# A decoder layer on one core: the cross-mixing's first scores moved behind the last attention unit's scaling

**Profile.** The page is one execution under the profiler, slowest core; times in us unless marked ns, Lnnn a source line. Parts: engine busy times, 40 slices in busy tenths (PEclk is TensorE's granted clock), DMA queues, the critical chain, the costliest instruction groups (busy, mean ns, idle before and its releaser), DMA issues.

```text
span 1497.0 us, 23827 instructions
## 1 busy us (share of the span) xinstructions
PE 1362.1 (91%) x6406; PEld 1122.4 (75%) x6407; DVE 939.2 (63%) x1701; ACT 664.3 (44%) x1426; POOL 746.4 (50%) x792
## 2 busy tenths in 40 slices
PE   4978989999999998999999877988999999989996
PEld 3756768778677776877877566777998888879885
DVE  5636767777777776767777658657553334334664
ACT  2335655555554655546556334423223444434221
POOL 1116768777777777867777611030722223322332
PEclk9998999999999999999999989988999999999998
DMA  5237867777777777776774300351633434442453
GB/s 200 101 118 224 245 188 233 222 204 228 207 216 228 201 225 205 220 228 195 226 202 134 97 14 1 64 179 42 249 111 123 134 130 133 160 152 85 153 152 118
DMA packets 145186, 245.03 MB, mean 164 GB/s; under 512 B 35089, under 2 KB 61713, under 8 KB 143730
## 3 DMA queue, kind: packets, MB, share of 16 engines
q1 hardware_dynamic: 88034, 106.39, 23.9%
q0 software_dynamic: 30272, 106.59, 23.0%
q10 hardware_dynamic: 26832, 31.48, 7.0%
HBM read 128.88 MB, written 48.37 MB: 118 GB/s over the span
## 4 chain that ended last, share of the span: by engine, by line
PE 29%; DMA 8%; DVE 6%; ACT 4%; issue 4%; POOL 3%; ACTq 1%; DVEq 0%; POOLq 0%; SPq 0%
PE bank L307 9%; PE bank L308 8%; PE bank L309 8%; DMA rows<-sorted_rows 4%; DMA picked<-sorted_rows,choice_row 4%; POOL pT L721 1%; PE bank L1624 1%; DVE xn L1050 1%; ACT probs L944 1%; DVE stats L1037 1%; DVE xnT L1065 1%; POOL picked L823 1%; PE bank L1582 1%; ACT probs L833 1%; ACT ew L833 0%
## 5 line engine op out<-in xcount | busy, mean ns | idle before, releaser
L721 POOL TENSOR_TENSOR pT<-block_t,pT 128x512 fp32r<-128x512 f32 x256 | 328.2, 1292 | 122.6 <-ACT pT L833 121.8
L887 ACT ACTIVATE probs<-bank,negmax 128x512 f32<-128x512 f32 x256 | 175.9, 687 | 324.4 <-DVE negmax L1135 275.0
L1123 DVE STREAM_TRANSPOSE block_t<-regroup 128x512 f32<-128x512 f32 x256 | 178.9, 699 | 33.5 <-DMA regroup<-probs 33.5
L307 PE MATMUL bank<-ew,xT 128*128 128x352 f32 (+1 forms) x544 | 187.3, 344 | 3.2 <-DVE xT L1348 3.0
L308 PE MATMUL bank<-ew,xT 128*128 128x352 f32 (+1 forms) x544 | 180.5, 332 | 0.0
L309 PE MATMUL bank<-ew,xT 128*128 128x352 f32 (+1 forms) x544 | 180.3, 331 | 0.0
L1135 DVE TENSOR_REDUCE negmax<-bank 128x1 f32<-128x512 f32 x256 | 173.5, 678 | 10.0 <-PE bank L309 9.2
L782 POOL TENSOR_TENSOR ew<-ew_raw,ew 128x1408 f32 (+5 forms) x29 | 65.5, 2281 | 193.4 <-ACT ew L833 193.4
L833 ACT ACTIVATE pT<-block_t 128x512 fp32r<-128x512 f32 x256 | 158.6, 621 | 0.9 <-DVE block_t L1123 0.7
L498 POOL DMA_DIRECT2D regroup<-probs x256 | 127.1, 503 | 29.8 <-ACT probs L887 25.4
L307 PE MATMUL bank<-ckvT,qT 128*128 128x512 f32 x256 | 107.5, 420 | 35.2 <-ACT probs L887 23.3
(11 more groups left out here) (204 smaller groups left out, 3088.0 us busy)
## 6 DMA issues: line engine op xcount, KB each, us to landing
cqT<-cq_latents POOLq DMA_DIRECT2D x30, 1536.0 KB, 9.5
regroup<-probs SPq DMA_DIRECT2D x512, 64.0 KB, 3.1
regroup<-probs ACTq DMA_DIRECT2D x256, 64.0 KB, 3.2
regroup<-probs POOLq DMA_DIRECT2D x256, 64.0 KB, 2.7
inv_row<-inverse_sums SPq DMA_DIRECT2D x64, 256.0 KB, 3.8
sorted_rows<-zero_rows SPq DMA_DIRECT2D x60, 256.0 KB, 6.8
ew_raw<-gate_up_w POOLq DMA_DIRECT2D x10, 1408.0 KB, 6.5
sorted_rows<-y_out ACTq DMA_DIRECT2D x36, 256.0 KB, 2.1
```

Of the source, the lines that this page charges most:

```text
L307: pe.matmul(acc, lhs[1], rhs[0], start=first, stop=False)
L721: pool.tensor_tensor(pT[:, 1, j, :], block_t[:, j], f32(pT[:, 0, j, :]), ALU.subtract).then_inc(pt_low, 1)
L887: act.activation(probs[:, (u + 1) % 2, :, s, :], bank[s % 2][:].rearrange("p (a k) -> p a k", a=G), ACT.Exp, bias=negmax[:, n % 8:n % 8 + ...
L1123: dve.transpose(block_t[:, j].rearrange("p (b r) -> p b r", r=32), regroup[:, w % 2].rearrange("p g t (j k) -> p (g t) j k", j=QT)[:, :, j ...
```

**Starting point.**

| | before |
|---|---|
| median of 3 executions | 1493.05 us (1489.17 to 1494.84) |
| the profiled execution | 1498.65 us, span 1497.0 us |
| TensorE busy | 1362.1 us (91%) |
| VectorE busy | 939.2 us (63%) |
| ScalarE busy | 664.3 us (44%) |
| GpSimd busy | 746.4 us (50%) |
| the chain of waits | TensorE 29%, DMA 8%, VectorE 6%, ScalarE 4% |

**Computes.**

```
x = x + attention(layernorm(x))          # 16 heads on latents of 128 and 384, x is (4, 512, 512) float32
x = x + mixing(layernorm(x), ctx)        # q, k = ctx Wq, ctx Wk; softmax(q k^T) of each batch
                                         # mixes the 512 rows: einsum('bln,bmn->blm')
x = x + experts(layernorm(x))            # router, top 2 of 8 experts, and a shared one
```

**Patch.** On ScalarE and VectorE alone, the opening of step 66 (two scores, two transposed row tiles) is taken out of its place before the iteration and is called inside it, at s == 2, behind the scaling of the last unit and the residual sum at s == 1. On all engines the second batch's context moves from step 66 to step 67, and its statistics from step 67 to step 68, where they stand between the transposed splits. The first two normalised row tiles of the second batch move from step 68 into the mixing, behind its projection.

```diff
@@ opening @@
                     rows3(0, s)
-                context(1)
             if u == UNITS + 3:
...
                 for s in range(2, QT):
                     rows3(0, s)
-                for s in range(QT):
-                    stats3(1, s)
-                var3(1)
+                context(1)
             if u == UNITS + 4:
-                std3(1)
                 for s in range(2, QT):
                     invert(0, s)
                 for s in range(QT):
                     turn(0, s)
-                for s in range(2):
-                    center3(1, s)
+                    stats3(1, s)
+                var3(1)
+                std3(1)
@@ mixing @@
-                    for s in range(2, QT):
+                    for s in range(0 if b == 0 else 2, QT):
                         center3(b + 1, s)
@@ ScalarE, iteration @@
+                    if s == 2 and u == UNITS + 2:
+                        first_scores()
                     if s == 2 and has(u + 2):
@@ ScalarE @@
-            laps(act, iteration, openings(mixing_weights, ctx_part, project_part, exp_tile, scale_probs, turn_part, none, none,
-                                          none, none, rows3_part))
+            steps = openings(mixing_weights, ctx_part, project_part, exp_tile, scale_probs, turn_part, none, none,
+                             none, none, rows3_part)
+            first_scores = steps.pop(UNITS + 2)
+            laps(act, iteration, steps)
@@ VectorE @@
-            laps(dve, iteration, openings(none, none, project_low, score_max, invert3, turn_low, stats3, var3, none, center3,
-                                          rows3_low))
+            steps = openings(none, none, project_low, score_max, invert3, turn_low, stats3, var3, none, center3,
+                             rows3_low)
+            first_scores = steps.pop(UNITS + 2)
+            laps(dve, iteration, steps)
```

**After the run.** The kernel needs nearly the same time, 0.26% less.

| | before | after |
|---|---|---|
| median | 1494.51 us (22 runs, 1488.09 to 1498.89) | 1490.70 us (22 runs, 1484.47 to 1499.91) |
| ratio after to before | | 0.9974, 95% interval 0.9962 to 0.9986 |
| the profiled execution | 1498.65 us, span 1497.0 | 1494.91 us, span 1493.3 |
| TensorE busy | 1362.1 us | 1359.4 us (91%) |

The change makes the kernel faster by 0.26%, about 3.9 us, with an interval of 2.1 to 5.7 us (from the ratio and its interval).

The account below looks back on a forecast made before the run. Where the change acts, TensorE was taken not to be the limit but to wait for short chains through VectorE, ScalarE and GpSimd. Terms -3.4 - 3.0 + 1.0 = -5.4 us gave 1487.6 us, range 1482 to 1493.

Parts of the forecast that it names:

- the last unit's scaling: VectorE, ahead of the scores: starts near 856.2 instead of 860.18, split ends near 859.3, product at about 859.9 instead of 864.09.
- The first score maxima: VectorE, opening of the mixing: start about 4 us later, behind the next residual sum.
- the second pair of splits of the transposed row tiles (xnT): End of the reordered opening: ends near 870.1 where it ended at 873.47, 3.4 us earlier.
- The statistics' 3.0 us: Four row statistics and variance (2.46 us and some 0.5 us) leave the place before the reciprocals: another 3.0 us gained.
- the statistics cost little at their new place: Statistics put between the transposed splits: claimed to cost little, no size given.
- The two more normalisations: Ahead of the second batch's scores: a pair took 0.99 us undisturbed, 3.07 beside a GpSimd subtraction; charged 1.0 us.
- The way to slower: GpSimd stretches all four normalisations, lowered clock spreads over following products: eats 6.4 us and 3 more, 1496 us; slower: 0.05.
- the second wait: TensorE, 4.55 us until the second pair of transposed probabilities may be written; hangs on the reciprocals.
- the gain would be carried to the end: Behind the changed code: the chain into the expert stage should carry the -5.4 us to the end.

**Why the prediction was right, and where it was off.**

The prediction was 1487.6 us, 5.4 us less than before, within 0.5%; the measured time is 1490.7 against 1494.51, 3.9 us less (2.1 to 5.7). The main cause is the one it named: TensorE waited for chains that VectorE ran in an unlucky order. The mixing's first scores stood ahead of the last attention unit's scaling, so that TensorE waited 4.28 us for the split of the scaled product, and the second batch's statistics, 3.0 us, stood ahead of the reciprocals that a later TensorE wait hangs on. The change reorders both. In the traces the stretch from the last output product ahead of the first scores to the second batch's first score maximum shrank from 40.94 to 35.50 us, by 5.44, and by 5.84 in a second trace. Step by step:

- With the scores behind it, the last unit's scaling was to start near 856.2, its split to end near 859.3, and the output product that waits for the split to start near 859.9 instead of 864.09. On the clock of the trace before (the trace after reaches the start of the stretch 2.57 us sooner, 850.86 against 853.43) they came at 856.18, 859.27 and 859.72. Here the reading of the order held to 0.2 us; the product before the wait is the fourth of its pair, not the third as the prediction has it, which changes no time. With only the scores put back ahead of the scaling, TensorE waited 3.47 us for the split again and the stretch was 38.96 us.
- The first score maxima were to start about 4 us later, and the second pair of splits of the transposed row tiles (xnT) still to end 3.4 us earlier. It ended 4.0 us earlier: with the statistics put back to their old place right behind those splits, and the two normalisations to theirs, the statistics started 16.09 us into the stretch instead of 20.04. This term was the one mis-sized most, by 0.6 us. How much of the 4.0 us the order gave, and how much the clock, which before was at its lower level (1.2 GHz) behind the 4.28 us wait, was not separated.
- The statistics' 3.0 us came out in full where TensorE waits: with the statistics and the normalisations put back, the second pair of transposed probabilities came 23.14 us into the stretch, with the change 20.14. That the statistics cost little at their new place, between the splits of the transposed probabilities, is nearly so: at the next output product the gain of the change over that kernel is 2.66 us (873.21 - 850.86 = 22.35 against 878.82 - 853.81 = 25.01), so about 0.3 us went back.
- The two more normalisations ahead of the second batch's scores were charged 1.0 us and cost 0.9: from the first split of that batch's projection to its first score maximum it took 6.55 us instead of 5.65, and 5.66 again with the pair put back into the waiting time of the step before. Just ahead of that, from the last output product to that split, it took 6.60 us instead of 6.32. These 0.3 us are within the scatter of that part: the change traced once more took 6.19 there.
- The way to slower was that all four normalisations would be stretched by GpSimd and the lower clock of TensorE spread over the following products. Only one of the four was held (its row stands below). The granted clock of 860 to 870 went from 0.66 to 1.00, and the lower level remained behind the second wait alone (0.66 in 870 to 880).
- The sum of the parts measured, -4.0 - 2.7 + 0.9 + 0.3, gives -5.5 and so, but for rounding, the stretch (-5.44), against the -5.4 foreseen. That the errors of the terms cancel is luck.

That the gain would be carried to the end could not be read from a single pair of traces. In the first pair 3.7 us were left at the end, of which 2.57 had been there before the changed code was reached. Behind the stretch, where nothing was changed, the first trace of the change took 606.9 us and the kernel before 602.6. The lead shrank among the routed experts: at one of their first row tiles it was 8.99 us, at one of the last 3.77. The timeline of VectorE at these two tiles, before and then after:

```profile
1148.82 0.73 DVE L1343 STREAM_TRANSPOSE bank<-rows 128x512 f32<-128x512 f32 x1 [5.29 <-DMA rows<-sorted_rows]
...
1344.52 0.73 DVE L1343 STREAM_TRANSPOSE bank<-rows 128x512 f32<-128x512 f32 x1 [4.51 <-DMA rows<-sorted_rows]
```

```profile
1139.83 0.73 DVE L1348 STREAM_TRANSPOSE bank<-rows 128x512 f32<-128x512 f32 x1 [4.52 <-DMA rows<-sorted_rows]
...
1340.75 0.73 DVE L1348 STREAM_TRANSPOSE bank<-rows 128x512 f32<-128x512 f32 x1 [6.06 <-DMA rows<-sorted_rows]
```

The change traced a second time, on another chip, reached the same two tiles 9.39 and 8.88 us ahead of the kernel before (at 1139.43 and 1335.64), 2.1 of them from ahead of the stretch, and took 600.1 us behind the stretch. So the loss of the first trace does not always go with the change; one of 3 to 4 us each time would leave 1.4 to 2.4 us, at the low end of the measured 2.1 to 5.7. Over seven traces, five of them of other orders of the same work, that part varied from 600.1 to 606.9 us and the part before the stretch from 850.5 to 856.3. The waits for rows from memory vary too (4.51 and 6.06 us above); that they make up the whole of the scatter is not shown. The prediction's 1487.6 also started from the three runs' 1493.05; with 22 runs the kernel before stands at 1494.51, which accounts for 1.5 of the 3.1 us between forecast and time. Whether the remaining 1.6 us are lost behind the stretch or are noise, the interval of 2.1 to 5.7 us leaves open.

**What to carry to other kernels.**

Where two pipelines meet, ask of every in-order engine which of its next instructions some other engine waits for, and put that one ahead of work that itself waits: here the same instructions in another order took 5.4 us out of the stretch, and 3.9 us (2.1 to 5.7) off the whole kernel. Such a move takes partners with it: with the second context left ahead of the split on GpSimd, the same reorder made the stretch 3.8 us longer instead (one trace). Gains of this size are measured in a trace from a common start to a common end around the change, since the rest of the execution moves by as much on its own.

**What the runs showed of the hardware.**

Four normalisations in a row beside a GpSimd subtraction took 3.98 us where two took 3.07: the delay is paid once, by one instruction. The line's own view after the change, from 881 to 887 (duration in ns, least, median and most), and the same for 882.5 to 884 alone:

```profile
L1051 DVE TENSOR_SCALAR xn<-resid,moments,rstd x4: 534/536/2615, 881.9 to 885.3; 128x512 f32<-128x512 f32 x4
...
L1051 DVE TENSOR_SCALAR xn<-resid,moments,rstd x1: 2615/2615/2615, 882.3 to 882.3; 128x512 f32<-128x512 f32 x1
```

GpSimd's subtraction beside them, behind an equal one that met no normalisation:

```profile
867.21 2.35 POOL L755 TENSOR_TENSOR ctxT<-ctx_raw,ctxT 128x1024 fp32r<-128x1024 f32 x1 [10.51 <-ACT ctxT L830]
...
882.17 2.46 POOL L755 TENSOR_TENSOR ctxT<-ctx_raw,ctxT 128x1024 fp32r<-128x1024 f32 x1 [5.23 <-ACT ctxT L830]
```

Three of the four keep 0.53 us, and the second lasts 2.62: from 882.3 to 884.9, just past the end of the subtraction at 884.63. The Trainium skill, SBUF — State Buffer, section "Who interferes with whom", says that VectorE's two-port instructions and GpSimd share a port pair that the one that issues first keeps for its whole instruction, while the other waits. With that the trace agrees: the first normalisation was already running when the subtraction is recorded to start (881.85 against 882.17) and was not held, the second was held until GpSimd was done, and the last two ran at full pace behind it. The subtraction took 2.46 us where the equal one took 2.35; that the 0.11 us are its own wait for the first normalisation is not shown.
